# Constant products of 64 columns, chunk 0's first norm and decays on VectorE, and a new order of the products, in a fused mixing and expert kernel

### What does this kernel compute?

```python
def attn(x):                                  # B = 2, T = 1024, C = 128
    xn = layernorm(x, ln_gamma, ln_beta)
    k, v, r = xn @ Wk.T, xn @ Wv.T, xn @ Wr.T
    kv = k * v
    csum = cumsum(kv * sigmoid(time_decay) ** t, axis=1)
    wkv = sigmoid(time_first) * kv + sigmoid(time_decay) * shift_by_one(csum)
    return (sigmoid(r) * wkv) @ Wo.T

def ffn(x):                                   # the attention runs over the 2 rows of the batch, 16 heads of 8
    hn = layernorm(x, ln1_w, ln1_b)
    q, k, v = split(hn @ in_proj_w.T + in_proj_b)
    x1 = x + softmax(causal(q k / sqrt(8))) v @ out_proj_w.T + out_proj_b
    hn2 = layernorm(x1, ln2_w, ln2_b)
    gates = top2(softmax(hn2 @ router_w.T))   # of 8 experts, F = 256
    y = sum over experts e of (gelu(hn2 @ w1[e]) * gates[e]) @ w2[e]
    return x1 + y

x = layernorm(x + attn(x))
out = layernorm(x + ffn(x))
```

### What does the change do?

A constant product writes 64 columns instead of 128, and the numbers of them between the stages are new (94 products in all before, 85 after). The key product of the mixing layer comes behind the value product and signals by itself, the receptance product waits for the key's copy and signals by itself. In the attention, query and value-out products are made from `hnT` before the difference column `hd` is there (`make_qo`), key and value differences after it (`make_kv`), and query, key, score and attention output lie in other banks than before. For chunk 0, the decay product and the normalized rows `hn` are made by VectorE instead of GpSimd and ScalarE, with the reciprocal roots made in two steps. The statistics of x1 are taken for each batch row apart, the first of them before the attention's output is there. The first expert of each chunk makes its four products with `x_hi` first and waits for `x_lo` only then. The orders of all five engines are new; below are their opening parts. The k, r and v products of chunk 2 stand before `up(0)` in the old order and behind it in the new one.

```diff
             def rstd1(c):
                 wait(pool, xp_set, c + 1 - R)
-                wait(pool, hn_set, c + 1 - R)
+                if c == R:
+                    pool.wait_ge(hn_first_set, 1)
+                wait(pool, hn_set, c - R)
                 to_rstd(c, 1, 2)
+
+            def rstd1_first():
+                to_rstd(0, 1)
+
+            def rstd1_second():
+                pool.wait_ge(ln_var[1], 1)
+                pool.tensor_tensor(rstd[:, 1, 0, 1], var_eps[:, 1, 0, 1], neg_half[:, 1], ALU.pow).then_inc(rstd1_both, 1)
 
...
             def shifts(c):
+                if c == 0:
+                    pool.wait_ge(rstd1_both, 1)
                 pool.wait_ge(ln_rstd[1], c + 1)
...
             def wkv_ins(c):
-                if c == 0:
-                    pool.wait_ge(tab_step, TAB_STEPS)
+                assert c > 0
                 pool.wait_ge(kv_set, c + 1)
...
             constants(); identity(); load_decay(); head_blocks_below(); head_blocks_above(); rstd0(0); sigmoid_exp()
-            wkv_ins(0); rstd0(1); negate_mean(0); rstd1(0); shifts(0); wkv_ins(1); xb_rows(0); rstd0(2); res_rows(0)
-            rstd2(0); negate_mean(1); rstd1(1); shifts(1); rstd0(3); wkv_ins(2); xb_rows(1); res_rows(1); rstd2(1)
...
+            rstd0(1); negate_mean(0); rstd1_first(); rstd1_second(); shifts(0); xb_rows(0); rstd0(2); wkv_ins(1)
+            res_rows(0); rstd2(0); negate_mean(1); rstd1(1); shifts(1); xb_rows(1); rstd0(3); wkv_ins(2)
...
             def k_copy(c):
-                act.wait_ge(kr_made, c + 1)
+                act.wait_ge(k_made, c + 1)
                 wait(act, kv_set, c + 1 - R)
                 nc.scalar.copy(k_cols[:, c % R, :], KR[:, 0:N]).then_inc(k_set, 1)
 
             def r_gate(c):
-                act.wait_ge(kr_made, c + 1)
+                act.wait_ge(r_made, c + 1)
                 wait(act, mixed_set, c + 1 - R)
                 nc.scalar.activation(r_tanh[:, c % R, :], KR[:, N:2 * N], ACT.Tanh, scale=0.5).then_inc(r_set, 1)
 
...
             def q_copy(c):
-                act.wait_ge(kq_made, c + 1)
+                act.wait_ge(q_made, c + 1)
                 wait(act, qk_set, c + 1 - R)
-                affine(q_cols[:, c % R, :], QK[:, TB:N], 1.0, BQ).then_inc(q_set, 1)
+                affine(q_cols[:, c % R, :], QK[:, 0:TB], 1.0, BQ).then_inc(q_set, 1)
 
             def score_tanh(c):
                 act.wait_ge(score_made, c + 1)
                 wait(act, pv_set, c + 1 - R)
-                nc.scalar.activation(s_tanh[:, c % R, :], QK[:, 0:TB], ACT.Tanh,
+                nc.scalar.activation(s_tanh[:, c % R, :], QK[:, TB:2 * TB], ACT.Tanh,
                                      scale=0.5 * SCORE_SCALE).then_inc(s_tanh_set, 1)
 
...
-            mix_weights(); xnT_cols(0); k_copy(0); r_gate(0); att_weights(); rout_weights(); value_out_weights()
-            xnT_cols(1); high_w1(0); k_copy(1); hn_rows(0); xp_rows(0); hnT_cols(0); r_gate(1); high_w1(1)
-            high_w1(2); q_copy(0); high_w1(3); score_tanh(0); xnT_cols(2); hn2T_cols(0); high_x(0); k_copy(2)
...
+            mix_weights(); xnT_cols(0); k_copy(0); att_weights(); rout_weights(); r_gate(0); value_out_weights()
+            high_w1(0); xnT_cols(1); hnT_cols(0); xp_rows(0); q_copy(0); high_w1(1); k_copy(1); score_tanh(0)
+            high_w1(2); r_gate(1); high_w1(3); hn2T_cols(0); high_x(0); logits_copy(0); gelu(0, 0); gelu(0, 1)
+            route_tanh(0); hn_rows(1); gelu(1, 0); gelu(1, 1); hnT_cols(1); xp_rows(1); gelu(2, 0); gelu(2, 1)
...
             def keep_busy(n):
                 for _ in range(n):
-                    nc.tensor.matmul(D[1][:, 0:P], ones[:, :], ones[:, :], start=True, stop=True)
+                    nc.tensor.matmul(D[1][:, 0:P // 2], ones[:, :], ones[:, 0:P // 2], start=True, stop=True)
...
-            def make_kr(c):
+            def make_k(c):
                 if c == 0:
                     pe.wait_ge(mix_wT_set, 1)
                 pe.wait_ge(xnT_set, c + 1)
                 wait(pe, u_set, c)
-                project(KR[:, 0:N], mix_wT[:, 0, :], xnT[:, c % R, :])
-                project(KR[:, N:2 * N], mix_wT[:, 2, :], xnT[:, c % R, :]).then_inc(kr_made, 1)
+                project(KR[:, 0:N], mix_wT[:, 0, :], xnT[:, c % R, :]).then_inc(k_made, 1)
...
+            def make_r(c):
+                pe.wait_ge(k_set, c + 1)
+                project(KR[:, N:2 * N], mix_wT[:, 2, :], xnT[:, c % R, :]).then_inc(r_made, 1)
+
             def make_mix(c):
                 pe.wait_ge(mixed_set, c + 1)
-                pe.wait_ge(k_set, c + 1)
                 for b in range(B):
                     last = project(KR[:, b * P:(b + 1) * P], mixed[:, c % R, b * P:(b + 1) * P], mix_wT[:, 3, :])
                 last.then_inc(mix_made, 1)
 
             def turn_hn(c):
-                pe.wait_ge(hn_set, c + 1)
-                wait(pe, s_tanh_set, c)
+                if c == 0:
+                    pe.wait_ge(hn_first_set, 1)
+                else:
+                    pe.wait_ge(hn_set, c)
+                wait(pe, x1_set, c)
                 for b in range(B):
                     last = turn(QK[:, b * P:(b + 1) * P], hn[:, c % R, b, :])
                 last.then_inc(hn_turned, 1)
 
-            def make_kq(c):
+            def make_qo(c):
+                if c == 0:
+                    pe.wait_ge(att_wT_set, 1)
+                    pe.wait_ge(value_out_set, 1)
+                pe.wait_ge(hnT_set, c + 1)
+                wait(pe, logits_set, c)
+                project(QK[:, 0:TB], att_wT[:, 0, :], hnT[:, c % R, 2, :]).then_inc(q_made, 1)
+                project(AT[:, P:2 * P], hnT[:, c % R, 0, :], value_out_wT[:, :]).then_inc(o_made, 1)
+
+            def make_kv(c):
                 if c == 0:
                     pe.wait_ge(att_wT_set, 1)
                 pe.wait_ge(hd_set, c + 1)
-                project(QK[:, 0:TB], att_wT[:, 1, :], hnT[:, c % R, 1, :])
-                project(QK[:, TB:N], att_wT[:, 0, :], hnT[:, c % R, 2, :]).then_inc(kq_made, 1)
-
-            def make_vo(c):
-                if c == 0:
-                    pe.wait_ge(att_wT_set, 1)
-                    pe.wait_ge(value_out_set, 1)
-                pe.wait_ge(hd_set, c + 1)
                 wait(pe, logits_set, c)
-                project(AT[:, 0:P], att_wT[:, 2, :], hnT[:, c % R, 1, :])
-                project(AT[:, P:2 * P], hnT[:, c % R, 0, :], value_out_wT[:, :]).then_inc(vo_made, 1)
+                project(AT[:, 0:P], att_wT[:, 1, :], hnT[:, c % R, 1, :])
+                project(AT[:, 2 * P:3 * P], att_wT[:, 2, :], hnT[:, c % R, 1, :]).then_inc(kdvd_made, 1)
 
             def make_score(c):
                 if c == 0:
                     pe.wait_ge(heads_set, 2)
                 pe.wait_ge(qk_set, c + 1)
-                project(QK[:, 0:TB], head_ones[:, :], qk[:, c % R, :]).then_inc(score_made, 1)
+                project(QK[:, TB:2 * TB], head_ones[:, :], qk[:, c % R, :]).then_inc(score_made, 1)
 
             def make_att(c):
                 pe.wait_ge(pv_set, c + 1)
-                project(AT[:, 2 * P:3 * P], pv[:, c % R, :], att_wT[:, 3, :]).then_inc(att_made, 1)
+                project(QK[:, 2 * P:3 * P], pv[:, c % R, :], att_wT[:, 3, :]).then_inc(att_made, 1)
 
...
-                if e == 0:
-                    pe.wait_ge(x_lo_set, end)
                 if k < E:
                     pe.wait_ge(w1_lo_set, e + 1)
                 if k == 0:
...
                     pe.wait_ge(att_b_set, 1)
                 hi = x_hi[:, first:end, :].rearrange("p c n -> p (c n)")
                 lo = x_lo[:, first:end, :].rearrange("p c n -> p (c n)")
+                if e == 0:
+                    pe.wait_ge(x_hi_set, end)
+                    for t in range(FT):
+                        wait(pe, hid_set, FT * (k - 1) + t + 1)
+                        f = slice(t * P, (t + 1) * P)
+                        nc.tensor.matmul(Z[t][:, 0:width], w1_hi[:, e, f], hi, start=True, stop=False)
+                        nc.tensor.matmul(Z[t][:, 0:width], w1_lo[:, e, f], hi, start=False, stop=False)
+                    pe.wait_ge(x_lo_set, end)
+                    for t in range(FT):
+                        f = slice(t * P, (t + 1) * P)
+                        nc.tensor.matmul(Z[t][:, 0:width], w1_hi[:, e, f], lo, start=False, stop=True).then_inc(z_made, 1)
+                    return
                 for t in range(FT):
                     wait(pe, hid_set, FT * (k - 1) + t + 1)
-                    z = Z[t][:, 0:width]
                     f = slice(t * P, (t + 1) * P)
-                    nc.tensor.matmul(z, w1_hi[:, e, f], hi, start=True, stop=False)
-                    nc.tensor.matmul(z, w1_hi[:, e, f], lo, start=False, stop=False)
-                    nc.tensor.matmul(z, w1_lo[:, e, f], hi, start=False, stop=True).then_inc(z_made, 1)
+                    nc.tensor.matmul(Z[t][:, 0:width], w1_hi[:, e, f], hi, start=True, stop=False)
```

(157 more changed lines are left out.)

125 lines of the change are left out of this document (23 added, 102 removed).

### What did one profiled run look like?

One profiled execution on the slowest core, in us unless ns is written; L12 is line 12 of the kernel. 1 busy time (PEld: TensorE's weight loads), 2 busy tenths in 40 slices (PEclk: granted clock), 3 DMA queues, 4 the chain that ended last, 5 costly groups with the idle time before them and its releaser, 6 DMA issues.

```text
span 169.6 us, 4275 instructions
## 1 busy us (share of the span) xinstructions
PE 162.7 (96%) x1353; PEld 160.0 (94%) x1353; DVE 131.2 (77%) x583; ACT 88.9 (52%) x249; POOL 50.6 (30%) x85
## 2 busy tenths in 40 slices
PE   7999999999999999999999999999999999999970
PEld 7999999899999999999999999999999999999960
DVE  2766759599998898798888987997679887876452
ACT  3232660394586557635864676478543854364510
POOL 6330623350452604416214053062013511301001
PEclk9999999999999999999999999999999999999996
DMA  3439910000000000000110001000000011000101
GB/s 84 103 85 323 259 34 4 0 0 0 4 4 0 6 0 0 6 0 0 31 37 2 0 0 35 0 0 23 14 2 0 4 33 31 4 0 0 31 4 31
DMA packets 8437, 5.06 MB, mean 30 GB/s; under 512 B 1624, under 2 KB 7904, under 8 KB 8416
## 3 DMA queue, kind: packets, MB, share of 16 engines
q1 hardware_dynamic: 8352, 4.79, 10.2%
q0 software_dynamic: 64, 0.00, 0.0%
HBM read 3.74 MB, written 1.05 MB: 28 GB/s over the span
## 4 chain that ended last, share of the span: by engine, by line
PE 61%; DVE 1%; POOLq 0%; issue 0%; DVEq 0%
PE D L596 28%; PE Z L582 7%; PE Z L583 7%; PE Z L584 7%; PE KR L452 4%; PE AT L452 3%; PE QK L452 2%; PE TV L452 1%; PE AT L449 1%; PE QK L449 1%; DVE res L898 1%; POOLq L37 0%; PE TV L449 0%; DVE stats L632 0%; DVE res L647 0%
## 5 line engine op out<-in xcount | busy, mean ns | idle before, releaser
L596 PE MATMUL D<-w_sb,hid 128*128 128x128 f32 x512 | 67.5, 276 | 0.0
L413 ACT ACTIVATE hid<-Z 128x256 f32<-128x256 f32 x128 | 46.3, 383 | 39.3 <-PE Z L584 39.0
L596 PEld LDWEIGHTS D<-w_sb,hid 128*128 128x128 f32 x512 | 62.1, 192 | 0.0
L898 DVE SCALAR_TENSOR_TENSOR res<-D,gates,res 128x128 f32<-128x128 f32 x128 | 38.8, 345 | 12.4 <-PE D L596 11.5
L582 PE MATMUL Z<-x_hi,w_hi 128*128 128x256 f32 x128 | 42.1, 329 | 0.0
L244 POOL TENSOR_TENSOR rstd<-var_eps,neg_half 128x2 f32<-128x2 f32 (+1 forms) x32 | 25.9, 809 | 39.8 <-DVE var_eps L642 38.9
L583 PE MATMUL Z<-x_lo,w_hi 128*128 128x256 f32 x128 | 36.0, 281 | 0.0
L584 PE MATMUL Z<-x_hi,w_lo 128*128 128x256 f32 x128 | 35.9, 281 | 0.0
L456 PE MATMUL D<-ones 128*128 128x128 f32 x188 | 25.4, 293 | 1.0 <-POOL ones L209 1.0
L456 PEld LDWEIGHTS D<-ones 128*128 128x128 f32 x188 | 24.3, 208 | 1.1 <-POOL ones L209 1.0
L582 PEld LDWEIGHTS Z<-x_hi,w_hi 128*128 128x128 f32 x128 | 24.3, 190 | 0.4 <-issue 0.2
(11 more groups left out here) (105 smaller groups left out, 218.5 us busy)
## 6 DMA issues: line engine op xcount, KB each, us to landing
x_rows<-in_L_attn_x SPq DMA_DIRECT2D x8, 128.0 KB, 4.8
w_sb<-in_L_ffn_w SPq DMA_DIRECT2D x1, 1024.0 KB, 7.3
out<-res SPq DMA_DIRECT2D x8, 128.0 KB, 1.8
att_w<-in_L_ffn_in_proj_w SPq DMA_DIRECT2D x1, 192.0 KB
mix_w<-in_L_attn_Wk SPq DMA_DIRECT2D x1, 64.0 KB, 2.2
mix_w<-in_L_attn_Wv SPq DMA_DIRECT2D x1, 64.0 KB, 2.4
mix_w<-in_L_attn_Wr SPq DMA_DIRECT2D x1, 64.0 KB, 2.3
mix_w<-in_L_attn_Wo SPq DMA_DIRECT2D x1, 64.0 KB, 2.3
```

Source lines behind the costliest of these rows:

```text
L413: nc.scalar.activation(hid[:, k % HG, t, 0:width], Z[t][:, 0:width], ACT.Gelu).then_inc(hid_set, 1)
L596: last = nc.tensor.matmul(D[k % 2][:, b * P:(b + 1) * P], hid[:, k % HG, t, b * P:(b + 1) * P], w2_sb[:, e, t, :], start=(t == 0), stop=(t ...
L898: last = dve.scalar_tensor_tensor(out=res[:, c, b, :], in0=D[k % 2][:, n * P:(n + 1) * P], scalar=gates[:, c, b, e:e + 1], in1=res[:, c, b ...
```

### What were the times without the change?

| | |
|---|---|
| time, median of 3 runs | 171.21 us (170.64 to 171.35) |
| the profiled execution's own time | 171.29 us |
| its span | 169.6 us |
| TensorE busy | 162.7 us (96%), 1353 passes |
| VectorE busy | 131.2 us (77%) |
| ScalarE busy | 88.9 us (52%) |
| GpSimd busy | 50.6 us (30%) |
| constant products (L456), busy | 25.4 us, 188 passes |
| down products (L596), busy | 67.5 us, 512 passes |
| granted TensorE clock, mean | 0.99 |

### What happened to the run time?

The kernel now needs 2.3% more time.

The kernel after the change takes 174.99 us (174.75 to 175.39); the kernel before, run beside it, 171.28 us. The ratio is 1.0227, with a 95% interval of 1.0195 to 1.0259: the change makes the kernel 2.3% slower.

The account below looks back on a forecast made before the run. TensorE was taken to bound the kernel from the first expert on, so the opening decides: 5.8 us earlier, less 1.5 us only moved and 0.4 us of waits, 171.2 - 3.9 = 167.3 us, 165.0 to 170.2 us in 8 of 10 cases.

Parts of the forecast that it names:

- That TensorE bounds the kernel from the first expert on, and that the opening decides: TensorE was busy 122.90 of 123.00 us from 37 to 160 us; time is won or lost before the first expert, at 34.28 us.
- That a constant pass of 64 columns takes 0.09 us, and 0.12 to 0.15 in the beginning, so that all 170 hold TensorE for 17 us instead of 24: In the opening: the 170 narrower constant passes hold TensorE some 17 us, where the 188 old ones held about 24 us.
- 7 were forecast: In the opening: the us of TensorE time that the narrower and fewer constant passes were to free, before dependences took some back.
- That the first passes would be cheaper too: At the start of the opening: constant passes take 0.12 to 0.15 us each, where the first 28 took about 0.20 us.
- mere rival: Opening: half-width constants leave TensorE at its 0.20 us pace, roughly 80 real passes cost up to 8 us, about 175 us; slower 0.11.
- That chunk 0's chain gets shorter by the moves to VectorE and the new products' order: In the opening: VectorE's two rows take 0.60 us where ScalarE's took 0.88, and GpSimd's 1.20 us power is split.
- That this brings the first expert forward by 5.8 us: End of the opening: the first expert begins near 28.5 us instead of 34.28 us.
- my sum: For the opening: constants at 0.09 us a pass free 7 us, dependences take back 1.5 us, the first expert comes 5.8 us earlier.
- That dependences of chunk 0, the loads of the mixing weights and of w1, take back 1.5 us: In the opening: waits for these loads, which the new ScalarE order meets earlier, cost 1.5 us or so of the 7.
- That 1.5 us of work only moves behind the first expert, and 0.4 us goes to new waits: Chunk 2's 8 product passes move behind the first expert, leaving 4.3 us; waits in the rewritten order take 0.4 us.
- my allowance: The 0.4 us taken off the gain for new waits in the rewritten order.

### Why was the prediction wrong?

Main cause: the narrower constant products keep TensorE at its slow pace until about 15 us instead of 6 us: the first 28 passes take 0.215 us each, a pass at the quick pace 0.111 us. With constants of 128 columns and the rest of the change kept, the kernel takes 171.15 us instead of 174.99; with constants of 64 columns as the only change, the kernel before goes from 170.92 to 174.77 us. Either way the width alone is worth 3.8 us, the whole loss. With only the first 14 constant products at 128 columns and all the others at 64, the new kernel takes 171.10 us, so it is the first ones that count.

- **That TensorE bounds the kernel from the first expert on, and that the opening decides:** the first is right: TensorE is busy for 121.75 of 122 us between 42 and 164 us. The second holds for the effect of the width, which puts the first expert's begin from 31.91 to 35.92 us and leaves the part behind it as long as it is (132.2 and 132.3 us). It doesn't hold for the rest of the change, which costs 2.4 us behind the first expert's begin, as told in the last of these points.
- **That a constant pass of 64 columns takes 0.09 us, and 0.12 to 0.15 in the beginning, so that all 170 hold TensorE for 17 us instead of 24:** this step failed, in both sizes. The first 28 take 0.215 us each, and at the quick pace it is 0.111 us, no less than with 128 columns. The new kernel's constants hold TensorE for 24.5 us and those of the kernel before for 25.4 us: 0.9 us less, where 7 were forecast. The 0.09 us came from four passes of 8 columns, which take 0.37 us from their first start to the next product's, and so few passes are no measure of a long run. Their weight loads, of 128 columns each like those of the constants, start (35.00 - 34.56) / 4 = 0.11 us apart in the new kernel (rows below). Each pass has such a load of its own, and passes of 64 and of 128 columns come at the same pace, 0.111 and 0.112 us, so I read the load as what keeps the narrow ones from being quicker. No run changed the load. For 128 columns the stream may do as much, as a pass of 256 columns takes 0.22 us. The Trainium skill, "TensorE: Matmul & The Clock Gate", section "LDWEIGHTS (loading the stationary operand)", gives a load's time as its number of columns divided by 1.2, in ns; my estimate from it for 128 columns is 107 ns. At the quick pace the trace is near it, with 0.111 us a pass. At the slow pace a pass of 64 columns takes 0.215 us, twice that figure, and there the measurement decides.
- **That the first passes would be cheaper too:** the reverse happened, and it is the main cause. What the first passes do to the pace of all that follow was treated as a mere rival, at a chance of 0.11 for a slower kernel. The rival's time, about 175 us, is what came out, and its first step is the one that the runs show, but that the time fits is luck. It let the slow pace hold through the whole opening, and it held until 15 us; it charged some 80 real passes, and before the first expert the traces have 63 of them in the kernel before and 55 in the new one; it left out that constants slow down too; and it added its 8 us to 167.3 us, where 3.8 us on 171.15 us were measured. From there on 64 columns kept the quick pace. Passes of 64 columns take 0.215 us in one state and 0.111 us in the other, close to the ratio of the two clock levels of 1.2 and 2.4 GHz, though the granted clock reads 1.00 in both. The Trainium skill, same page, section "What's actually happening", says that the array's default state is a throttled clock which activity releases; the slow beginning of every run here agrees.
- **That chunk 0's chain gets shorter by the moves to VectorE and the new products' order:** the rows bear it out as far as they go. With constants of 128 columns the first norm takes 3.0 us from the begin of `u_rows` to the end of `hn` (14.66 to 17.68 us), and took 4.2 us (15.74 to 19.97) in the kernel before. The second norm is ready at 26.38 us, where it was ready at 30.01 us. There are also 36 constant passes fewer between the transposes of the first norm's rows and the attention's output product, about 4.0 us at 0.112 us a pass. Which part of the 3.6 us is due to the moves, to the order and to these passes was not tried.
- **That this brings the first expert forward by 5.8 us:** with the constants at 128 columns it is 2.4 us (34.28 to 31.91). The norm that is ready at 26.38 us waits behind 54 constant passes until 29.32 us. With 28 passes there, the transposes follow the norm at once and the kernel takes 168.99 us, 1.15% less than before. So the numbers of constants, taken as 0.09 us a pass in my sum, were too high for the 0.11 us that a pass takes: at 0.20 us for the first 28 and 0.111 us for the other 142 they hold some 21.4 us, an estimate, 2.6 us less than the 24 us of the kernel before instead of 7. The sum had a slip as well: 7 us less 1.5 us is 5.5 us, not 5.8.
- **That dependences of chunk 0, the loads of the mixing weights and of w1, take back 1.5 us:** not as named. With constants of 128 columns TensorE waits 0.41 us for the load of `out_b_rows` and 0.34 us for ScalarE's `hnT` before the first expert, and not for those weights.
- **That 1.5 us of work only moves behind the first expert, and 0.4 us goes to new waits:** the first holds. From the first expert's begin to the last down product it is 132.2 us with constants of 128 columns (31.91 to 164.15) and was 129.8 us (34.28 to 164.09): 2.4 us more, 1.5 of it the moved passes (two of 0.11 us and six of about 0.22 us). The other 0.9 us is twice my allowance. Half of it is one wait of 0.45 us: the second expert's products wait for ScalarE's gelu of the first. By the new order both of the first expert's halves end in their `x_lo` products and nothing stands between the two experts; that this is the reason was not tried. Another 0.3 us is a wait of a late chunk's transposes for ScalarE's `hn`, behind 120 us. The rest was not followed up. Together with the 2.4 us won in the opening this gives zero, which is what the new kernel with 128 columns shows (ratio 1.0012, 0.9997 to 1.0026).

Weight loads of the four passes of 8 columns in the new kernel, and the next loads:

```profile
34.56 0.53 PEld L466 LDWEIGHTS AT<-rout_wT,hn2T 128*128 128x128 f32 x4
35.00 0.97 PEld L470 LDWEIGHTS D<-ones 128*128 128x128 f32 x8
```

The second norm of chunk 0 and the last down products in the new kernel with constants of 128 columns:

```profile
25.78 0.60 DVE L676 TENSOR_SCALAR hn<-x,moments,rstd 128x128 f32<-128x128 f32 x2 [0.16 <-POOL rstd L248]
...
162.20 1.95 PE L625 MATMUL D<-w_sb,hid 128*128 128x128 f32 x16
```

The waits of TensorE in the same kernel, by releaser (us in total, times, longest), where the 0.45 us is rounded to 0.5:

```profile
PE Z L611 <- ACT hid L428: 0.5, 1, 0.5
PE Z L466 <- DMA out_b_rows<-in_L_ffn_out_proj_b: 0.4, 1, 0.4
PE QK L466 <- ACT hnT L328: 0.3, 1, 0.3
PE QK L463 <- ACT hn L328: 0.3, 1, 0.3
```

### What carries over to other kernels?

Constant products that fill an opening do two jobs: they bring TensorE to its quick pace, and they hold a place in its fixed order. For the first job the first ones have to be wide enough, and only a run tells (14 products of 128 columns were enough here, of 64 they were not); after that half the columns neither cost nor saved anything here, with 128 columns of weights loaded for each pass. To shorten the second job, take products out, by comparing when the next real product's input is ready with when the constants end: 13 products fewer gave 2.2 us here. And read the pace of passes from their starts, before and after a change in the opening: here neither the busy share (1.00) nor the granted clock (1.00) showed the slow one. Nor does a busy share of 1.00 behind the opening say that nothing changed there: compare how long that part takes (2.4 us more here).

### What did the runs show of the hardware?

- In both kernels constant passes of 64 columns, issued without a gap from 1.05 us on, did not bring TensorE to its quick pace (0.215 us a pass in the first 28, 7 passes in the microsecond from 9 us); it came at about 15 us, after the first real products of 128 and 256 columns. With 128 columns it came at about 6 us, before the first 28 passes were over, which took 4.95 to 5.56 us to the next start instead of 6.03. Whether it is the streamed columns or something else about the wider pass that counts was not tried.
- At the quick pace, 64 and 128 columns both take 0.11 us a pass (54 passes in 5.97 and in 6.03 us), and 256 columns take 0.22 us.
- Four passes that stream only 8 columns have their weight loads 0.11 us apart as well, as the constant passes of 64 and 128 columns do.
- 64 columns held a pace that was quick already: 32 passes from 14.43 us at 0.110 us each, (17.95 - 14.43) / 32, where the next product began at 17.95 us.
